# One attention and expert kernel: the query multiplied where TensorE left it, projection and logits parted

**Profiler page.** How to read it: one execution, slowest core, us unless ns; L and a number is a source line. 1 busy time by engine, 2 the same in 40 slices (tenths; PEclk the granted TensorE clock), 3 DMA queues, 4 the chain that set the end, 5 groups by cost and what they waited for, 6 DMA issues and landing times.

```text
span 451.9 us, 9026 instructions
## 1 busy us (share of the span) xinstructions
PE 373.8 (83%) x2238; PEld 357.6 (79%) x2239; DVE 281.3 (62%) x747; ACT 222.1 (49%) x518; POOL 280.9 (62%) x301
## 2 busy tenths in 40 slices
PE   4676737768888684297999999999999999999990
PEld 4576726657887583197899999999999999999990
DVE  2276784288797648894466665666656566665650
ACT  2474532624445441194455555565555555555550
POOL 0255774677775632003388887878788888888763
PEclk9696665996999555555999999999999999999997
DMA  6979690001332353101145444444445444444432
GB/s 187 261 219 275 185 264 26 0 1 45 97 104 83 117 161 112 12 1 36 49 64 82 68 79 71 75 71 74 71 74 75 71 80 67 79 69 76 73 50 26
DMA packets 45815, 41.05 MB, mean 91 GB/s; under 512 B 14041, under 2 KB 39868, under 8 KB 45788
## 3 DMA queue, kind: packets, MB, share of 16 engines
q0 software_dynamic: 13824, 16.98, 23.6%
q1 hardware_dynamic: 31964, 23.77, 19.2%
HBM read 25.75 MB, written 14.98 MB: 90 GB/s over the span
## 4 chain that ended last, share of the span: by engine, by line
PE 50%; DMA 1%; issue 0%; POOLq 0%; DVE 0%; POOL 0%; ACT 0%; SPq 0%; ACTq 0%; DVEq 0%
PE moe_ps_y L1186 9%; PE moe_ps_h L1172 5%; PE moe_ps_gt L1161 3%; PE moe_ps_u L1161 3%; PE moe_ps_gt L1165 3%; PE moe_ps_gt L1162 3%; PE moe_ps_gt L1164 3%; PE moe_ps_u L1162 3%; PE moe_ps_gt L1163 3%; PE moe_ps_y L1188 3%; PE moe_ps_u L1165 3%; PE moe_ps_u L1163 3%; PE moe_ps_u L1164 3%; PE moe_ps_x L1152 2%; PE moe_ps_x L1153 2%; PE moe_ps_y L1185 2%
## 5 line engine op out<-in xcount | busy, mean ns | idle before, releaser
L1125 POOL DMA_INDIRECT out<-moe_y,idx_map x71 | 112.9, 1591 | 29.4 <-issue 19.8
L1117 POOL DMA_INDIRECT moe_xt<-rows,idx_map x71 | 69.8, 982 | 56.6 <-POOLq L946 30.5
L1269 ACT ACTIVATE moe_yy<-moe_ps_y,moe_xt 128x384 f32<-128x384 f32 x71 | 41.3, 582 | 71.6 <-PE moe_ps_y L1186 47.6
L1186 PE MATMUL moe_ps_y<-wd,moe_h_hi 128*128 x213 | 70.1, 353 | 0.6 <-DVE moe_h_lo L1332 0.6
L1340 DVE TENSOR_TENSOR moe_y<-moe_yy 128x192 f32<-128x192 f32 x71 | 25.5, 360 | 57.0 <-ACT moe_yy L1269 50.6
L1249 ACT ACTIVATE moe_x_hi<-moe_ps_x 128x256 fp32r<-128x256 f32 x71 | 27.3, 385 | 33.1 <-PE moe_ps_x L1153 31.1
L1332 DVE TENSOR_TENSOR moe_h_lo<-moe_ps_h,moe_h_hi 128x384 fp32r<-128x384 f32 x71 | 39.6, 558 | 2.7 <-ACT moe_h_hi L1261 0.5
L1186 PEld LDWEIGHTS moe_ps_y<-wd,moe_h_hi 128*128 128x128 f32 x213 | 40.2, 189 | 1.1 <-issue 1.1
L1316 DVE TENSOR_TENSOR moe_x_lo<-moe_ps_x,moe_x_hi 128x128 fp32r<-128x128 f32 x71 | 20.7, 291 | 30.1 <-ACT moe_x_hi L1249 25.3
L1326 DVE TENSOR_TENSOR moe_hid<-moe_ps_u,moe_sg 128x384 f32<-128x384 f32 x71 | 38.8, 547 | 0.0
L1188 PE MATMUL moe_ps_y<-wd,moe_h_lo 128*128 x142 | 35.6, 251 | 0.0
(11 more groups left out here) (216 smaller groups left out, 1077.4 us busy)
## 6 DMA issues: line engine op xcount, KB each, us to landing
xs<-in_x SPq DMA_DIRECT2D x8, 384.0 KB, 6.7
conv_stage<-in_wgu SPq DMA_DIRECT2D x8, 384.0 KB, 4.4
conv_stage<-in_wgu SPq DMA_DIRECT2D x16, 192.0 KB, 5.1
rows<-attn_xr SPq DMA_DIRECT2D x8, 384.0 KB, 2.7
out<-xs SPq DMA_DIRECT2D x8, 384.0 KB, 3.2
wd<-in_down SPq DMA_DIRECT2D x8, 288.0 KB, 4.5
conv_xta<-in_xT SPq DMA_DIRECT2D x8, 256.0 KB, 4.7
moe_xt<-rows,idx_map POOLq DMA_INDIRECT x71
```

The lines of the kernel that those rows point to most:

```text
L1117: nc.gpsimd.indirect_dma_start(xt[:, slot, :], None, rows.ap(), bass.IndirectOffsetOnAxis(ap=idx_map[:, j, 0:1], axis=0)).then_inc(gathere ...
L1125: nc.gpsimd.indirect_dma_start(out, bass.IndirectOffsetOnAxis(ap=idx_map[:, j, 1:2], axis=0), y[:, j % YR, :], None, compute_op=ALU.add).t ...
L1186: ins = nc.tensor.matmul(both, hi, halves, start=(k == 0), stop=(k == 2))
L1269: nc.scalar.activation(yy[:, s].rearrange("p h c -> p (h c)"), ps_y[:, s, 0:2 * C], ACT.Copy, scale=xt[:, slot, bass.ds(GC + e, 1)]).then_ ...
```

**Old kernel.**

| what | value |
|---|---|
| time, median of 3 runs (lowest to highest) | 452.82 us (447.74 to 453.52) |
| profiled execution: its time, its span | 453.5 us, 451.9 us |
| busy PE, PEld, DVE, ACT, POOL | 83%, 79%, 62%, 49%, 62% |
| first instruction of the attention stage on PE | 71.2 us |
| first and last product of scores on DVE (L797) | 86.8 us, 149.3 us |
| last `shift` of POOL (L484) starts | 162.9 us |
| last copy of logits on ACT (L681) ends | 175.3 us |
| granted clock 84 to 92, 92 to 100.5 us | 1.00, 1.00 |
| granted clock 100.5 to 112, 112 to 121, 121 to 130 us | 0.66, 0.86, 1.00 |
| PE busy in 84 to 92 us, in 92 to 100.5 us | 5.45 us, 5.61 us |

**Computes.**

```python
def attn(x, Wq, bq, Wk, bk, Wv, bv):             # x: normalised tokens
    q = (x @ Wq + bq).reshape(b, s, 12, 16)
    k = broadcast(x @ Wk + bk, 12 heads); v = broadcast(x @ Wv + bv, 12 heads)
    q = q * cos + rotate_half(q) * sin;   k = k * cos + rotate_half(k) * sin
    a = softmax(einsum('bsid,bsjd->bsij', q, k) * 16 ** -0.5, axis=-1)
    return einsum('bsij,bsjd->bsid', a, v).reshape(b, s, 192)

t = t + attn(ln(t), ...)
t = t + ffn(ln(t), ...)                          # ffn: the two experts with the highest
                                                 # logits ln(t) @ gate_w.T, weighed
```

**Change tried.** The query stays in PSUM and DVE multiplies it there; ACT copies only key and value (48 of 240 columns) to `kv`. The weighed value goes to a tile of its own, `pv`. The logits leave the bank of the projection for that of the router's transposes, with semaphores of their own, and PE runs project, turn, logits, turn_route in an iteration. ACT normalises the router's rows of quad n - 2 at the end of iteration n, where it took those of n - 3 in the middle. The filling products in the loop are gone (those ahead of it stay). The splits of the down weights are spread: ACT 4 ahead of the loop and one in each of 4 iterations, POOL 3 ahead and one in each of 5.

```diff
...
         xa, xb = a.sb("xa", [P, RING, QT * P]), a.sb("xb", [CB + 1, RING, QT * P])
         ra = a.sb("ra", [P, 6 * P])
-        qkv = a.sb("qkv", [P, RING, QT, QW])
+        kv, pv = a.sb("kv", [P, RING, QT, QW - C]), a.sb("pv", [P, QT, C])
...
         ps_ra, ps_rb = a.ps("ps_ra", [P, 512]), a.ps("ps_rb", [P, 512])
         ps_q = a.ps("ps_q", [P, RING, 2, 512])
-        ps_lg = slice(2 * QW, 2 * QW + QT * EXPERTS)
...
+                def project(i, s):
+                    q = quad(i, s)
+                    pe.wait_ge(prod_done, freed(q))
+                    pe.wait_ge(kv_done, freed(q))
+                    pe.wait_ge(ev_done, made(q))
+                    for t in range(QT):
+                        at = ps_q[:, s, t // 2, (t % 2) * QW:(t % 2 + 1) * QW]
+                        nc.tensor.matmul(at, xa[:, s, bass.ts(t, P)], wqa[:], start=True, stop=False)
+                        ins = nc.tensor.matmul(at, xb[:, s, bass.ts(t, P)], wqb[:], start=False, stop=True)
+                    ins.then_inc(proj_done, 1)
...
                 def turn_route(i, s):
                     q = quad(i, s)
                     pe.wait_ge(rev_done, q + RING)
-                    keep_busy(ps_ra, 5)
+                    pe.wait_ge(lg_done, q + RING)
                     pe.wait_ge(xr_done, made(q))
                     flat = xr[:, s].rearrange("p t c -> p (t c)")
                     for k in range(6):
@@ -616,49 +626,41 @@
                         ins = nc.tensor.transpose(bank, flat[:, bass.ts(k, P)], eye[:])
                     ins.then_inc(rtr_done, 1)
...
-                def products(i, s, project=True, route=True):
-                    q = quad(i, s)
-                    pe.wait_ge(cp_done, freed(q))
-                    if project:
-                        keep_busy(ps_q[:, s, 0], 5)
-                        pe.wait_ge(ev_done, made(q))
-                        for t in range(QT):
-                            at = ps_q[:, s, t // 2, (t % 2) * QW:(t % 2 + 1) * QW]
-                            nc.tensor.matmul(at, xa[:, s, bass.ts(t, P)], wqa[:], start=True, stop=False)
-                            ins = nc.tensor.matmul(at, xb[:, s, bass.ts(t, P)], wqb[:], start=False, stop=True)
-                    if route:
-                        pe.wait_ge(rev_done, made(q - LAG_OUT))
-                        for h in range(2):
-                            pair = ps_q[:, s, 0, bass.ds(ps_lg.start + 2 * h * EXPERTS, 2 * EXPERTS)]
-                            for k in range(3):
-                                ins = nc.tensor.matmul(pair, ra[:, bass.ts(3 * h + k, P)], gate_w[:, bass.ts(k, 2 * EXPERTS)],
-                                                       start=(k == 0), stop=(k == 2))
-                    ins.then_inc(qkv_done, 1)
+                def logits(i, s):
+                    q = quad(i, s)
+                    pe.wait_ge(rev_done, made(q))
+                    for h in range(2):
+                        pair = ps_rb[:, bass.ds(2 * P + 2 * h * EXPERTS, 2 * EXPERTS)]
+                        for k in range(3):
+                            ins = nc.tensor.matmul(pair, ra[:, bass.ts(3 * h + k, P)], gate_w[:, bass.ts(k, 2 * EXPERTS)],
+                                                   start=(k == 0), stop=(k == 2))
+                    ins.then_inc(lg_mm_done, 1)
                 keep_busy(ps_ra, 8)
                 turn(0, 0)
                 pe.wait_ge(bias_row, 1)
+                keep_busy(ps_ra, 5)
                 for n in range(QUADS + LAG_OUT):
-                    products(*turned(0, n), project=n < QUADS, route=n >= LAG_OUT)
+                    if n < QUADS:
+                        project(*turned(0, n))
                     if n + 1 < QUADS:
                         turn(*turned(0, n + 1))
+                    if n >= LAG_OUT:
+                        logits(*turned(0, n - LAG_OUT))
                     if 0 <= n - LAG < QUADS:
                         turn_route(*turned(0, n - LAG))
...
-                    act.wait_ge(qkv_done, freed(q))
...
-                def copy_products(i, s, project=True, route=True):
-                    q = quad(i, s)
-                    act.wait_ge(qkv_done, made(q))
-                    if project:
-                        act.wait_ge(prod_done, freed(q))
-                        act.wait_ge(res_done, freed(q))
-                        for h in range(2):
-                            ins = nc.scalar.activation(qkv[:, s, 2 * h:2 * h + 2, :],
-                                                       ps_q[:, s, h, 0:2 * QW].rearrange("p (t c) -> p t c", t=2), ACT.Copy)
-                    if route:
-                        ins = nc.scalar.activation(lg[:, bass.ts(q - LAG_OUT, QT), :],
-                                                   ps_q[:, s, 0, ps_lg].rearrange("p (t e) -> p t e", t=QT), ACT.Copy)
-                    ins.then_inc(cp_done, 1)
+                def copy_key_value(i, s):
+                    q = quad(i, s)
+                    act.wait_ge(proj_done, made(q))
+                    act.wait_ge(pv_done, freed(q))
+                    for h in range(2):
+                        ins = nc.scalar.activation(kv[:, s, 2 * h:2 * h + 2, :],
+                                                   ps_q[:, s, h, 0:2 * QW].rearrange("p (t c) -> p t c", t=2)[:, :, C:QW], ACT.Copy)
+                    ins.then_inc(kv_done, 1)
+                def copy_logits(i, s):
+                    q = quad(i, s)
+                    act.wait_ge(lg_mm_done, made(q))
+                    nc.scalar.activation(lg[:, bass.ts(q, QT), :],
+                                         ps_rb[:, bass.ds(2 * P, QT * EXPERTS)].rearrange("p (t e) -> p t e", t=QT),
+                                         ACT.Copy).then_inc(lg_done, 1)
...
+                act.wait_ge(down_in, 16 * EXPERTS)
+                for e in range(2):
+                    split(e)
                 out_of_psum(0, 0)
-                act.wait_ge(down_in, 16 * EXPERTS)
-                for e in range(EXPERTS):
+                for e in range(2, 4):
                     split(e)
                 for n in range(QUADS + LAG_OUT):
-                    copy_products(*turned(0, n), project=n < QUADS, route=n >= LAG_OUT)
-                    if LAG <= n < QUADS:
-                        norm_route(*turned(0, n - LAG))
+                    if n < QUADS:
+                        copy_key_value(*turned(0, n))
                     if n + 1 < QUADS:
                         out_of_psum(*turned(0, n + 1))
+                    if n >= LAG_OUT:
+                        copy_logits(*turned(0, n - LAG_OUT))
                     if 0 <= n - LAG < QUADS:
                         route_out_of_psum(*turned(0, n - LAG))
                     if n < QUADS:
                         exponential(*turned(0, n))
-                    if QUADS - 1 <= n < QUADS + RING:
+                    if 0 <= n - RING < QUADS:
                         norm_route(*turned(0, n - RING))
+                    if n < 4:
...
-                    pool.wait_ge(cp_done, made(q))
...
                 def weigh_value(i, s):
                     q = quad(i, s)
                     pool.wait_ge(wt_done, made(q))
+                    pool.wait_ge(res_done, q + RING)
                     pool.sem_inc(pool_turn, 1)
                     w = wt[:, s].rearrange("p (t h) -> p t h", t=QT)
                     for h in range(2):
                         t = slice(2 * h, 2 * h + 2)
-                        ins = nc.gpsimd.tensor_tensor(qkv[:, s, t, 0:C].rearrange("p t (h d) -> p t h d", h=HEADS),
+                        ins = nc.gpsimd.tensor_tensor(pv[:, t, :].rearrange("p t (h d) -> p t h d", h=HEADS),
                                                       bcast(w[:, t, :], 3, HD),
-                                                      bcast(qkv[:, s, t, VC:VC + HD], 2, HEADS), ALU.mult)
+                                                      bcast(kv[:, s, t, 2 * HD:3 * HD], 2, HEADS), ALU.mult)
...
-                for e in range(EXPERTS - 3):
+                for e in range(3):
...
-                    if n < 3:
-                        split(EXPERTS - 3 + n)
+                    if n < EXPERTS - 3:
...
                     q = quad(i, s)
+                    dve.wait_ge(proj_done, made(q))
                     dve.wait_ge(kk_done, made(q))
                     for h in range(2):
                         t = slice(2 * h, 2 * h + 2)
+                        both = ps_q[:, s, h, 0:2 * QW].rearrange("p (t c) -> p t c", t=2)
                         ins = nc.vector.tensor_tensor(
-                            prod[:, t], qkv[:, s, t, 0:C].rearrange("p t (h d) -> p t h d", h=HEADS),
+                            prod[:, t], both[:, :, 0:C].rearrange("p t (h d) -> p t h d", h=HEADS),
                             bcast(kk[:, s, t, :], 2, HEADS), ALU.mult)
...
-                    nc.vector.tensor_tensor(at, at, qkv[:, s, :, 0:C], ALU.add).then_inc(res_done, 1)
```

(31 more changed lines are left out.)

**Estimate beforehand.** A GpSimd-ScalarE ring of 8.5 to 9.3 us was to pace the steady quads. Gains of 3.6, 3.4, 1.5, 1.2 and about 2 us sum to 11.7, less 1.7 for TensorE's clock: 443 us, range 436 to 452.

**Outcome.** New time over old: 0.985, so faster.

The changed kernel takes 445.16 us (median of 4 runs, 443.79 to 445.33) beside 452.38 us (median of 4, 447.74 to 453.52): a ratio of 0.985 with a 95% interval of 0.981 to 0.988. That is 7 us faster, and within 2%. The span of the profiled execution went from 451.9 to 443.4 us.

A forecast was written before the change was run, and what follows sets the result against it.

The forecast's parts named there:

- the class held a little less likely: Whole kernel: a time within 2% of the kernel before, chance 0.41, against 0.54 for faster by over 2%.
- The ring that was forecast for the steady quads: Attention's steady quads: key rotation, weighing, deviation on GpSimd, then normalising and copy on ScalarE, 8.5 to 9.3 us per turn.
- the tail: End of attention: no filling products, logits beside the transposes, expert choice still awaiting the last normalisation; about 2 us gained.
- the 1.7 us taken back for TensorE's clock: TensorE without filling, busy 6.4 to 6.7 us of 8.9: a spell at half clock likely, 1.7 us deducted.
- the gain at the two ends: Attention's start and end: claimed as where the gain lies, steady quads gaining only about 0.3 us each.
- 3.6 for fewer and earlier splits of the down weights: Before the first rotation: GpSimd's five splits become three and ScalarE splits earlier, gaining 3.6 us.
- 3.4 for the way to quad 2: First three quads: scores of quad 2 near 96 us instead of 102.6, another 3.4 us gained.
- old ring: Kernel before, around 140 us: ScalarE's copies and normalising alternating with TensorE's work through logits, one turn in 9.19 us.
- About 0.3 us each: Steady quads of attention: gain per quad, with five steady periods giving 1.5 us.
- The last product: Last score product on VectorE: takes half its contended 2.3 us, gaining 1.2 us.
- the other way: Five full quads: clock stays at half, TensorE needs about 12.3 us each, kernel ends near 460 us; no separate chance given.

**Why the time came as forecast, and where its terms were off.**

The forecast was 443 us, in a range of 436 to 452, with faster by over 2% a little more likely than within 2%. The kernel took 445.16 us, ratio 0.985 (0.981 to 0.988): inside the range, and in the class held a little less likely. The ring that was forecast for the steady quads is there. That the time came within 2.2 us owes something to luck: the gains of the attention stage add up to 7.9 us where 11.7 were summed, with the steady quads 2.1 us above their term and the start, the first quads and the tail 6.0 us below theirs, and the 1.7 us taken back for TensorE's clock hid part of it.

**The main cause.** None of the gain is left without the query in PSUM. With the query copied to SBUF again, the weighed value back in its place and all the rest of the change kept, the kernel took 454.34 us, 1.006 times the kernel before (1.003 to 1.009). It works in two ways, and from the first to the last product of scores (58.0 us in the changed kernel, 66.9 us with the query in SBUF) each is worth about 4.5 us. First, VectorE's product has one operand in PSUM: with both in SBUF and GpSimd's weighing beside it, two halves take 2.21 us and the weighing 1.95, with one in PSUM 1.02 and 1.63. With the query copied to SBUF but multiplied out of PSUM the kernel took 450.48 us instead of 454.34 (0.7 us of this step was a projection at half clock that ScalarE waited for, in two parts). The Trainium skill, "SBUF — State Buffer", section "Who interferes with whom", says that a VectorE instruction with two SBUF inputs contends with a GpSimd instruction that reads SBUF, and that one with at most one, outside the 2-port perf modes, does not; the trace agrees, with 542 to 558 ns for half a product in all 16 cases of the changed kernel and a median of 1176 ns before. Second, ScalarE copies 48 columns instead of 240, 0.36 us for 1.03, inside the ring that sets the pace: the rest, from 450.48 to 445.16 us, comes with this shorter copy and the weighed value's own tile (the two were not tried apart). The forecast had both ways in its sum for the new ring, but counted the gain at the two ends and did not say that all of it hangs on them.

**The new ring.** The forecast said that a ring, that is, a chain of waits that comes back to its own start, of key rotation, weighing, deviation, normalising and copy would pace the steady quads at 8.5 to 9.3 us. The trace of the changed kernel shows it link by link, 8.50 us from copy to copy at 121 to 130 us and 8.62 us on the mean, with nothing in it that waits for TensorE. What the forecast did not see is what stands behind it: with ScalarE's normalising of the router rows put back to quad n - 3, whose deviation is there long before, the ring is cut, and the full quads come 9.15 us apart, since VectorE is then full and meets GpSimd (its normalising of a quad takes 2.42 us for 1.60, a tiny subtraction 0.96 us for 0.21). The kernel took 443.82 us, ratio 0.985 (0.979 to 0.991), no measurable difference.

**The step that was mis-sized: the gain was put at the two ends.** Of 11.7 us forecast, 7.0 were for the first quads: 3.6 for fewer and earlier splits of the down weights ahead of them, 3.4 for the way to quad 2. The stage's start gave 2.2 us of the 3.6, counted from its first instruction. Even that takes in the clock: where TensorE was still at 0.50 three to six microseconds into the stage (0.92 in the changed kernel), the same splits gave a first product 14.85 and 14.98 us after the start instead of 13.42, for 15.65 before, so 0.7 to 0.8 us of gain. And with all splits put back to their old places the kernel took 444.24 us, with 1.4 of the 2.0 us by which its first product came later returned in the loop. The way from the first score product to that of quad 2 gave 0.9 us of 3.4: the forecast reckoned "no normalisation and no old ring" for the first three quads and forgot that VectorE goes through its own list there. Between quad 1 and quad 2 it works for nearly all of the 8.9 us, 0.87 us of it a tiny subtraction beside a split of GpSimd and 2.29 us a normalising beside the weighing.

**Steady quads: too small.** "About 0.3 us each", 1.5 us in five, became 0.72 us each, 3.6 us. The comparison was made with the 9.19 us of one late period, but the mean of before over the same five was 9.34 us.

**The last product: right.** Forecast 1.2 us; from the last product to the last `shift` (GpSimd's mean term of the normalisation) it was 13.81 us and is 12.57.

**The tail: forecast 2 us, found none.** From the last `shift` to the end of the early choice it is 12.21 us for 12.11. The filling products are gone, but a new wait stands in their place. ScalarE and TensorE of the changed kernel at the end (timeline of both, other engines left out):

```profile
149.82 2.74 PE L637 MATMUL attn_ps_rb<-gate_w,attn_ra 128*128 128x16 f32 x12 [0.96 <-ACT attn_ra L671]
...
152.15 1.86 ACT L500 ACTIVATE attn_xr<-xs,shift,rstd 128x192 f32<-128x192 f32 x4 [2.38 <-POOL shift L483]
...
153.92 0.18 ACT L685 ACTIVATE lg<-attn_ps_rb 128x32 f32<-128x32 f32 x1
...
154.19 1.09 PE L626 MATMUL attn_ps_ra<-eye,attn_xr 128*128 128x128 f32 x4 [1.63 <-ACT lg L685]
...
155.74 0.60 ACT L670 ACTIVATE attn_ra<-attn_ps_ra 128x512 f32<-128x512 f32 x1 [1.65 <-PE attn_ps_rb L626]
...
156.50 1.85 ACT L500 ACTIVATE attn_xr<-xs,shift,rstd 128x192 f32<-128x192 f32 x4
...
158.25 0.35 ACT L727 ACTIVATE pr<-lg 128x192 f32<-128x192 f32 x1
```

The router's transposes now share a bank with the logits and wait for the copy of the logits of the quad before. ScalarE makes this copy only behind its normalising (152.15 to 153.92), then TensorE transposes, then ScalarE copies the transposes, and only then does it normalise the last quad, at 156.50, though its `shift` was there at 154.21. The early choice follows that: its exponential runs at 158.25. The logits' products had ended at 152.56 us, so about 1.6 us of waiting come from that order. With the filling products put back into the changed kernel the early choice ends 27.0 us behind the last product instead of 24.8. So taking them out is worth about 2 us here, and the new wait takes most of it; the kernel without that wait was not tried.

**The clock.** The forecast took back 1.7 us for it and named 460 us as the other way. The granted clock did fall, to 0.55 between 100 and 110 us, and the projection of quad 4 then took from 105.5 to 111.8 us; the copy that follows came at 113.03 behind a split of ScalarE and had not waited for it. TensorE is off the ring of the changed kernel, so this spell at 1.2 GHz cost nothing: with the filling products back the clock between 130 and 140 us was 1.00 instead of 0.83 and the mean distance 8.75 us, not less. It is not far off: with them one copy waited 0.48 us for its projection, and with the normalising put back to quad n - 3 the last two waited 1.35 and 1.90 us. At the stage's start, where ScalarE's first copy waits for TensorE, the low clock does cost time, 1.4 us as told above. The order of TensorE's work is not what counts either: with the copy again waiting for the logits and the normalising at its old place, the kernel took 446.67 us, ratio 0.990 (0.985 to 0.995), with a stage of 96.4 us for 96.2 and full quads 9.1 to 9.2 us apart, as with the normalising put back alone.

What stays open: each part other than the query was taken back from the changed kernel and none shows a difference to it that is clear of noise, yet all of them together, with the query in SBUF, give a stage 4.0 us longer than before (108.1 for 104.1 us). With a long copy the new ring is the longer one (10.1 us for 9.3); that this is all of it was not tried, and neither was the query in PSUM alone on the kernel before.

**What to carry to other kernels.**

When VectorE and GpSimd both multiply out of SBUF at the same time, look first for an operand that already lies in PSUM and leave it there: it frees both engines and shortens the copy. After a reordering, follow the new ring link by link, and then ask what stands behind it, for a ring that is cut may only hand over to an engine that is full. Count the gain at a stage's start only where the engine that comes next has idle time, and read the granted clock of both traces there first; an earlier first quad was for the most part given back in the loop here.

**What the runs showed of the hardware.**

A very short VectorE instruction with two SBUF inputs can wait for a long one of GpSimd: 128 x 48 took 0.96 us instead of 0.21, and ended within 0.1 us of the end of a 1.40 us GpSimd split that had started 0.5 us before it; a like subtraction of the changed kernel took 0.95 us and ended at 101.54 us, beside a split that ended at 101.48 us. The profile books this as busy time and not as idle time, so an engine's busy share can hide a wait. The Trainium skill, "SBUF — State Buffer", section "Summary: rules for kernel authors", says that the second of two such instructions to issue waits until the first is done; the two ends, 126.85 and 126.78 us, agree with it. And VectorE's normalising, with one SBUF input and two per-partition scalars, is touched too: four of 128 x 192 took 1.60 us beside the key's rotation and 2.42 us beside the weighing.
